# Attention and a routed feed-forward: token rows gathered by inverted places, expert results scattered to a row per token and choice, five shared tiles moved behind the routed ones

### Which function is being tuned?

```python
def _swiglu(x, wg, wu, wd):
    return jax.nn.silu(x @ wg) * (x @ wu) @ wd
# attention, per batch of 256 queries
k_proj = jnp.einsum('bkd,qd->bkq', key, W_k) + b_k
scores = einsum('bqd,bkd->bqk', query, k_proj) + log(cell_mask) + log(seq_mask)[:, None, :]
x = x + einsum('bqd,od->bqo', softmax(scores) @ value, W_o) + b_o
# feed-forward on xf = layernorm(x)
xn = layernorm(xf) * ln_scale + ln_bias
probs = softmax(xn @ gate_w.T)
tk_probs, tk_idx = top_k(probs, 2)
w = one_hot_sum(tk_probs / (sum(tk_probs) + EPS), tk_idx)     # (2048, 8)
out = _swiglu(xf, sWg, sWu, sWd)
for e in range(8):
    out = out + w[:, e:e + 1] * _swiglu(xf, Wg[e], Wu[e], Wd[e])
return x + out
```

### What was edited?

- Token rows (the normalised x) are stored to a DRAM array `xrows` as the attention produces them. VectorE builds one-hot arrays of each choice's lane and tile; 32 accumulating matmuls invert the places, which gives for every expert slot the row to gather and the row to write. GpSimd gathers each expert tile's rows by an indirect DMA. The pad rows are no longer written; weights and numbers no longer travel with the rows.
- Expert results are scattered, without adding, to `ybuf`, a row for each token and choice. At the end they are loaded back, scaled by the weights and added to the residual and shared result in SBUF, and the output is stored once.
- Eleven shared tiles run ahead of the expert tiles and five behind them.
- The first eight expert tiles belong to experts 0 to 7 in order, whatever the routing; only the 31 others read the table. So the weight chunks of the later experts are split while the first expert tiles run. In the attention, chunks are split at steps 2, 4 and 6 (one each, by ScalarE and GpSimd) in place of five at steps 0 to 2 (by ScalarE and VectorE). Chunks 0 to 16 get their low part on GpSimd, for which ScalarE passes over them twice; 17 to 26 on VectorE.
- The gate preparation and its matmuls move from behind attention steps 0 and 1 to behind steps 2 and 4; some early loads change order; loops over batches and shared tiles are unrolled.

```diff
+CHUNKS = 3 * (E + 1)
+ATTN_CHUNKS = {2: 0, 4: 1, 6: 2}
+POOL_CHUNKS = 17
+EXPERT_CHUNKS = {0: (17, 18), 1: (19,), 2: (20, 21), 3: (22,), 4: (23, 24), 5: (25,), 6: (26,)}
+SHARED_CHUNKS = {0: (3, 4), 1: (5,), 2: (6,), 3: (7,), 4: (8, 9), 5: (10,), 6: (11,), 7: (12,), 8: (13, 14), 9: (15,), 10: (16,)}
+S0 = 11
+S1 = T - S0
+COMBINED = {2: range(0, 2), 3: range(2, 5), 4: range(5, 8)}
+LAST_COMBINED = 8
...
 # SyncE
+            def store_rows(c):
+                sp.wait_ge(xf_ready, c + 1)
+                sp.dma_start(xrows[c * S:(c + 1) * S, :].rearrange("(t p) d -> p t d", p=P), xf_rows(c)[:, :, :]
+                             ).then_inc(rows_stored[c % 2], 16)
...
+            for k in range(4):
+                sp.wait_ge(y_sent[k], 16 * ((ET - k + 3) // 4))
+            sp.wait_ge(d_done, S0 + ET)
+            for t in range(T):
+                sp.dma_start(yb[t], yb_v[t]).then_inc(y_loaded[t], 16)
+            for t in range(T):
+                sp.wait_ge(out_ready, t + 1)
+                sp.dma_start(out_v[t], x1[:, t, :]).then_inc(out_stored, 16)
...
 # GpSimd
-                        pool.indirect_dma_start(dispatch, bass.IndirectOffsetOnAxis(pos[k][:, t:t + 1], 0),
-                                                rows[:, t, :], None).then_inc(rows_sent[2 * k + half], 16)
...
-                pool.wait_ge(y_ready, i + T + 1)
-                at_least(pool, added, 16 * i)
-                alone(pool, pool_passed)
-                pool.indirect_dma_start(out, bass.IndirectOffsetOnAxis(tok[:, q:q + 1], 0), y[q], None,
-                                        compute_op=ALU.add).then_inc(added, 16)
...
+            def gather(i):
+
+                if i >= 4:
+                    pool.wait_ge(tg_done, i - 3)
+                pool.indirect_dma_start(xg[i % 4], None, xrows, bass.IndirectOffsetOnAxis(g_idx[:, i:i + 1], 0)
+                                        ).then_inc(xg_loaded[i % 4], 16)
+
+            def scatter(i):
+
+                pool.wait_ge(y_ready, S0 + i + 1)
+                pool.indirect_dma_start(ybuf, bass.IndirectOffsetOnAxis(s_idx[:, i:i + 1], 0), y[i % 4], None
+                                        ).then_inc(y_sent[i % 4], 16)
+
+            pool.wait_ge(pool_split, 14)
+            pool.wait_ge(pads_written, 16)
+            for q in range(2):
+                pool.wait_ge(rows_stored[q], 16 * B // 2)
+            pool.wait_ge(idx_ready, 1)
+            for i in range(4):
+                gather(i)
+            for c in range(14, POOL_CHUNKS):
+                split_lo(c)
+            for i in range(ET):
+                if i >= 1 and i + 3 < ET:
+                    gather(i + 3)
+                scatter(i)
+            for t in range(T):
+                pool.wait_ge(y_scaled, t + 1)
+                pool.wait_ge(first_added, t + 1)
+                pool.tensor_tensor(x1[:, t, :], x1[:, t, :], yb[t][:, 1, :], ALU.add).then_inc(out_ready, 1)
...
 # VectorE
             step(0, 0)
+            step(1, 1)
+            step(2, 0)
             gates()
-            step(1, 1)
...
+            def hot_lanes(k):
+
+                some = slice(k * T, (k + 1) * T)
+                dve.tensor_tensor(hot_lane[:, some, :], over_slots(lane[:, :], T), over_lanes(pos_lo[:, some], P),
+                                  ALU.is_equal).then_inc(hot_ready, 1)
...
+            for s, part in enumerate((logits, choices, places, positions, hot_tiles, lambda: hot_lanes(0),
+                                      lambda: hot_lanes(1), slots), 2):
+                shared(s, part)
...
+            for j in range(S1):
+                n = S0 + ET + j
+                h_low(n - 1)
+                h_mul(n, n % 2)
+                if j >= 1:
+                    y_shared(S0 + j - 1, n - 1)
+                for t in COMBINED.get(j, ()):
+                    add_first(t)
+            h_low(FT - 1)
+            for t in range(LAST_COMBINED, T - 1):
+                add_first(t)
+            y_shared(T - 1, FT - 1)
+            add_first(T - 1)
...
 # TensorE
+            def find_slots():
+
+                pe.wait_ge(hot_ready, 3)
+                for j in range(TOP_K * T):
+                    i = pe.matmul(bank[6][:, D:D + ET], hot_lane[:, j, :], hot_tile[:, j, :],
+                                  start=(j == 0), stop=(j == TOP_K * T - 1))
+                i.then_inc(inv_done, 1)
...
+            for s in range(5, S0 - 1):
+                shared(s, s, lambda: h_trans(s - 1))
+                if s == 9:
+                    find_slots()
+                down(s - 1, w_shared)
```

More of the change, by code:

```diff
@@ L33, with buffer_of, loads_of, last_in @@
 SX, SW, SG, SH = 2.0 ** 8, 2.0 ** 6, 2.0 ** 8, 4.0
[L36 to L40, removed]
+CHUNKS = 3 * (E + 1)
[7 more added lines that the diff above has]
+LAST_COMBINED = 8
+FT = T + ET
+def buffer_of(c):
+    return c % 4 if 4 <= c < 14 else c % 2
+def loads_of(c):
+    return sum(buffer_of(k) == buffer_of(c) for k in range(c + 1))
+def last_in(c):
+    return max((k for k in range(c) if buffer_of(k) == buffer_of(c)), default=None)
 def at_least(eng, sem, count):
@@ L80, in xattn_moe_kernel @@
         desc = sb("desc", [P, E, T])
-        tile_no = sb("tile_no", [1, ET, E], BF16)
+        tile_no = sb("tile_no", [1, ET - E, E], BF16)
+        lane = sb("lane", [P, P], F16)
+        tile_i = sb("tile_i", [P, ET], F16)
+        code = sb("code", [P, TOP_K, T], F16)
+        first_slot = sb("first_slot", [P, E])
+        pad_code = sb("pad_code", [P, 1])
+        hot_lane = sb("hot_lane", [P, TOP_K * T, P], F16)
+        hot_tile = sb("hot_tile", [P, TOP_K * T, ET], F16)
         tiny = sb("tiny", [P, 1])
         x1 = sb("x1", [P, T, D])
-        rows = sb("rows", [P, T, ROW])
+        xfb = [sb(f"xf{i}", [P, QT, D]) for i in range(2)]
         xt = sb("xt", [P, T, 2, DC, P], F16)
@@ L123, in xattn_moe_kernel @@
         rinv = sb("rinv", [P, QT])
-        xg = [slot[i][:, 0:ROW] for i in range(4)]
+        xg = [slot[i][:, 0:D] for i in range(4)]
         g_act = slot[4]
@@ L133, in xattn_moe_kernel @@
         y = [slot[8 + i // 2][:, (i % 2) * D:(i % 2 + 1) * D] for i in range(4)]
-        tok = sb("tok", [P, 4], U32)
+        yb = [two(w_hi[:, 3 * CH + i * 2 * I:3 * CH + (i + 1) * 2 * I].bitcast(F32)) for i in range(T)]
         def et(i):
@@ L150, in xattn_moe_kernel @@
         posf = small[:, 3:5, :]
[L151 to L154, removed]
+        pos_int = sb("pos_int", [P, 3, TOP_K * T], I32)
+        pos_lo = sb("pos_lo", [P, TOP_K * T], F16)
+        pos_hi = sb("pos_hi", [P, TOP_K * T], F16)
+        slot_f = slot[14][:, 0:8 * ET].rearrange("p (a i) -> p a i", a=8)
+        g_idx = sb("g_idx", [P, ET], U32)
+        s_idx = sb("s_idx", [P, ET], U32)
+        te_cmp = slot[13][0:1, 0:(ET - E) * E].rearrange("p (i e) -> p i e", e=E)
+        te_f = slot[13][0:1, 320:320 + 2 * (ET - E)].rearrange("p (a i) -> p a i", a=2)
+        te = sb("te", [1, ET - E], I32)
         wk_in, wo_in, cols_in, bo_in = sem("wk_in"), sem("wo_in"), sem("cols_in"), sem("bo_in")
@@ L286, in loads @@
[L286 to L320, removed]
@@ L339, in _ @@
[L339 to L349, removed]
@@ L364, in _ @@
[L364 to L369, removed]
+            sp.dma_start(xrows[N:N + P, :], pad_row).then_inc(pads_written, 16)
+            for b in range(B):
+                if b + 2 < B:
+                    load_x(b + 2, b % 2)
+                    load_dk(b + 2, b % 2)
+                if b >= 2:
+                    store_rows(b - 2)
+                if b + 2 < B:
+                    load_xq(b + 2, b % 2)
+                    load_mask(b + 2, b % 2)
+                    load_seq(b + 2, b % 2)
+                if b == 4:
+                    load_chunk(2)
+                if b == 5:
+                    load_chunk(3)
+                if b == 6:
+                    sp.wait_ge(gb_summed, 1)
+                    load_chunk(6)
@@ new lines, in _ @@
+            load_chunk(4)
+            sp.wait_ge(s_masked, B)
+            load_chunk(7)
+            store_rows(B - 2)
+            load_chunk(5)
+            store_rows(B - 1)
+            for c in range(8, CHUNKS):
+                load_chunk(c)
+            for k in range(4):
[6 more added lines that the diff above has]
+                sp.dma_start(out_v[t], x1[:, t, :]).then_inc(out_stored, 16)
@@ L425, in _ @@
             residual(0, 0)
[L426 to L438, removed]
@@ L478, in _ @@
-            for i in range(ET - 2, ET):
-                add_rows(i, i % 4)
-            pool.wait_ge(added, 16 * ET)
+            for b in range(B - 1):
+                masks(b + 1, (b + 1) % 2)
+                residual(b + 1, (b + 1) % 2)
+                if b in ATTN_CHUNKS:
+                    split_lo(ATTN_CHUNKS[b])
+            pool.iota(first_slot[:, :], pattern=[[P, E]], base=0, channel_multiplier=0,
+                      allow_small_or_imprecise_dtypes=True).then_inc(consts_made, 1)
@@ L485, in _, with split_hi @@
```

(139 more changed lines are left out.)

337 lines of the change are left out of this document (142 added, 195 removed).

### Where does the old version spend its time?

The page is one execution under the profiler, slowest core; times in us unless marked ns, Lnnn a source line. Parts: engine busy times, 40 slices in busy tenths (PEclk is TensorE's granted clock), DMA queues, the critical chain, the costliest instruction groups (busy, mean ns, idle before and its releaser), DMA issues.

```text
span 387.5 us, 7486 instructions
## 1 busy us (share of the span) xinstructions
PE 327.2 (84%) x2040; PEld 225.2 (58%) x2041; DVE 206.1 (53%) x485; ACT 167.3 (43%) x333; POOL 163.6 (42%) x127
## 2 busy tenths in 40 slices
PE   3459869998787899782499999999999999999950
PEld 3348658886454565441366666666666666666630
DVE  3556998987569986774043443443334434433420
ACT  2406635647685376462034344333443433334420
POOL 1836757652422267877103333333333333333331
PEclk9959999999899999999599999999999999999995
DMA  7855944611545579982313333334333333433221
GB/s 228 285 195 148 273 125 136 198 62 56 203 135 180 169 241 311 292 316 106 104 44 65 57 54 54 54 57 63 57 66 56 54 54 54 58 62 57 27 29 14
DMA packets 35087, 46.48 MB, mean 120 GB/s; under 512 B 3440, under 2 KB 30592, under 8 KB 35072
## 3 DMA queue, kind: packets, MB, share of 16 engines
q1 hardware_dynamic: 27920, 36.95, 31.2%
q0 software_dynamic: 7152, 9.34, 14.8%
HBM read 29.42 MB, written 16.86 MB: 119 GB/s over the span
## 4 chain that ended last, share of the span: by engine, by line
DMA 43%; PE 17%; issue 12%; DVE 11%; POOL 10%; ACT 3%; SPq 1%; POOLq 1%; DVEq 0%; ACTq 0%
DMA out_dram<-work,tok 37%; POOL dispatch L458 9%; PE bank L1025 9%; PE bank L1109 5%; DVE w_parts L667 2%; DMA stage<-in_experts_dram 2%; DMA dispatch<-pad_row 1%; DMA seq_log<-work 1%; PE bank L1126 1%; PE bank L1034 1%; PE bank L1018 1%; DMA wk<-in_wk_t_dram 1%; DMA dispatch<-rows,pos 1%; DVE rows L733 1%; DVE work L932 1%
## 5 line engine op out<-in xcount | busy, mean ns | idle before, releaser
L1109 PE MATMUL bank<-w_parts,work 128*128 (+1 forms) x1128 | 183.7, 318 | 9.3 <-DVE work L832 9.3
L1109 PEld LDWEIGHTS bank<-w_parts,work 128*128 128x128 f16 x1128 | 110.1, 98 | 77.0 <-DVE work L832 10.7
L470 POOL DMA_INDIRECT out_dram<-work,tok x39 | 60.5, 1552 | 132.8 <-DMA out_dram<-work,tok 114.5
L832 DVE TENSOR_TENSOR work<-bank,work 128x512 f16<-128x512 f32 x55 | 37.9, 689 | 63.4 <-ACT work L577 63.3
L589 ACT ACTIVATE work<-bank 128x256 f32<-128x256 f32 x39 | 14.9, 383 | 81.1 <-PE bank L1109 81.1
L1109 PE MATMUL bank<-w_parts,xt 128*128 128x512 f16 x192 | 45.5, 387 | 0.0
L572 ACT ACTIVATE work<-bank 128x512 f32<-128x512 f32 x55 | 32.8, 597 | 29.2 <-PE bank L1109 29.1
L458 POOL DMA_INDIRECT dispatch<-rows,pos x32 | 37.4, 1170 | 17.2 <-issue 8.8
L827 DVE SCALAR_TENSOR_TENSOR work<-bank,work 128x512 f32<-128x512 f32 x55 | 39.9, 725 | 4.1 <-PE bank L1109 2.9
L577 ACT ACTIVATE work<-bank 128x512 f16<-128x512 f32 x55 | 32.7, 594 | 16.5 <-PE bank L1126 11.5
L1126 PE MATMUL bank<-ident,work 128*128 128x128 f32 x220 | 33.7, 276 | 2.3 <-DVE work L827 2.3
(11 more groups left out here) (140 smaller groups left out, 326.7 us busy)
## 6 DMA issues: line engine op xcount, KB each, us to landing
stage<-in_experts_dram SPq DMA_DIRECT2D x19, 512.0 KB, 5.9
dispatch<-pad_row SPq DMA_DIRECT2D x8, 645.0 KB, 5.0
work<-dispatch SPq DMA_DIRECT2D x39, 129.0 KB
work<-in_experts_dram SPq DMA_DIRECT2D x8, 512.0 KB, 5.5
work<-in_ctx_dk_dram SPq DMA_DIRECT2D x8, 256.0 KB, 3.8
work<-in_x_dq_dram SPq DMA_DIRECT2D x8, 256.0 KB, 3.7
x<-in_x_dram SPq DMA_DIRECT2D x8, 256.0 KB, 5.4
work<-in_cell_mask_dram SPq DMA_DIRECT2D x8, 256.0 KB, 4.3
```

The source lines that it names most:

```text
L470: pool.indirect_dma_start(out, bass.IndirectOffsetOnAxis(tok[:, q:q + 1], 0), y[q], None, compute_op=ALU.add).then_inc(added, 16)
L832: dve.tensor_tensor(h_lo, bank[4][:, :], h_hi, ALU.subtract).then_inc(hlo_ready, 1)
L1109: i = pe.matmul(dst, a, w[:, part, :], start=(j == 0 and m == 0), stop=(j == n - 1 and m == 2))
```

### How fast was the old version?

| | |
|---|---|
| time, median of 3 | 390.99 us (390.59 to 393.38) |
| profiled execution: own time / span | 389.45 / 387.5 us |
| PE busy | 327.2 us (84%) |
| DVE / ACT / POOL busy | 206.1 / 167.3 / 163.6 us |
| granted TensorE clock, mean | 0.951 |
| DMA | 46.48 MB, 120 GB/s over the span |
| largest shares of the chain that ended last | DMA 43%, PE 17%, issue 12%, DVE 11%, POOL 10% |
| scatter of token rows (POOL DMA_INDIRECT, L458) | x32, 37.4 us busy |
| accumulating scatter of results (POOL DMA_INDIRECT, L470) | x39, 60.5 us busy, 132.8 us idle before them |

### What was predicted before the run?

TensorE was taken as fully busy in the expert stage, so gains came from its gaps: 6 + 9 + 2 + 4, about 21, plus 3 for shared pipeline waits, 24 of 391, giving 367 us, range 354 to 380.

### Faster or slower?

Change in run time: +1.7%.

The changed kernel takes 395.53 us (394.13 to 396.79) against 390.79 us for the kernel before in the same runs: a ratio of 1.0167, 95% interval 1.0124 to 1.0211. It is slower, by 1.7%. The profiled execution has a span of 395.0 us after 387.5.

What follows compares the result with a forecast made beforehand.

Steps and rivals of the forecast that it cites:

- ScalarE's double pass together with the one-hot arrays: In the shared tiles: 3 us lost to ScalarE passing twice over chunks and VectorE building one-hot arrays.
- The shared tiles: Shared tiles had waited on weight loads late in the stage: 5 us back, less 3 for one-hot arrays and double pass.
- The drain: Before the first expert tile: 12.4 us wait for scattered rows becomes about 4 of stall plus 2 of inverting matmuls, net 6.
- The expert tiles: In the expert stage TensorE is always busy, 4.55 us a tile, so removing the accumulating scatters' chain shortens nothing.
- The strongest way to be slower: GpSimd's queue handles each tile's gather and scatter in sequence, 7.6 against 4.55 us: near 486 us; slower given 0.05.
- The attention: TensorE's 9.5 us wait for gate preparation moves behind later steps and five chunk splits leave VectorE's first steps: 9 back.
- The end: The 13 us after TensorE finishes fall to about 9, with result loads 1 late: net 3 to 4 us saved.

### Why was the prediction wrong?

The prediction was 367 us, faster by 24; the kernel became slower, 395.53 against 390.79 us.

**The main cause.** But for 3 us, for ScalarE's double pass together with the one-hot arrays, the load and split of the expert weights were left out of the sum, and they set the time of the stretch behind the attention. With the 24 expert chunks neither loaded nor split, the kernel took 366.37 us, a ratio of 0.9442 to the kernel before against 1.0167: some 28 us. Before the change this work cost little that could be seen, as the chain of the kernel before ran through something else (start, us, what):

```profile
138.18 1.88 POOL dispatch L458
...
184.89 2.46 DMA dispatch<-rows,pos
187.52 2.06 DMA work<-dispatch
```

while VectorE ended its last split earlier:

```profile
175.95 1.23 DVE L667 SCALAR_TENSOR_TENSOR w_parts<-stage,w_parts 128x1024 f32 x1 [0.41 <-ACT w_parts L490]
```

GpSimd's 32 scatters of token rows, one behind the other, set the time from 138 us to the first expert tile, and the splits of the last 16 chunks lay beside them. This is read from the trace; no run left the splits out of the kernel before. The change took the scatters away and the splits came to light: 14 chunks beside eleven shared tiles and ten more beside the first seven expert tiles, on engines that work in order and serve the tiles too. That the run without the chunks lands on the predicted time is in part luck: against the kernel before, its tiles 0 to 18 and its attention gained 18.0 and 9.9 us where 11 and 9 had been counted, while its tiles 18 to 47 lost 4.8 where nothing was counted and its end lost 0.9 where 4 were to be gained.

**The shared tiles, the step that failed most.** The prediction gave 5 us back here and took 3 for the one-hot arrays and the double pass. Measured, tiles 0 to 10 took 67.37 instead of 55.43 us, 11.9 more; without expert chunks they took 54.87. The double pass was the wrong suspect: without ScalarE's second pass the kernel took 396.61 us, no change. GpSimd's low parts were a right one: without them tiles 0 to 18 took 112.49 us instead of 120.99, 8.5 less (the kernel took 383.81 us, but 3.5 us of that gain lie in later tiles, beside which none are made). While such a pass of 2.13 us runs, operations of VectorE that read both inputs from SBUF and are issued beside it end only with it (a routing operation took 2.18 us, and 0.29 with the passes left out); those that read one from TensorE's banks keep their time (0.67 us). The Trainium skill (SBUF — State Buffer, "SBUF: two separate sides") says that VectorE with two SBUF inputs and GpSimd lock a shared port pair for a whole instruction; the durations of 2.18 and 0.29 us agree with it. TensorE then waited 3.6 us for that operation, and its granted clock was 0.50 from 116 to 122 us. With the low parts on VectorE at the same places tiles 0 to 18 took 114.96 us (the kernel 389.48), so 6 of the 8.5 us are the price of the engine chosen. Of the other 19 us of the chunks' cost in these tiles, the runs do not separate the loads from ScalarE's first pass and VectorE's low parts of the later chunks.

**The drain.** The prediction turned the 12.4 us wait for scattered rows into 4 us of stall and 2 us of inversion. The inversion is cheap (32 matmuls in 0.97 us), and without expert chunks TensorE waited 1.1 us for the first gathered rows. But the first expert tile came 13.78 us after the last shared one ahead of it, 9.2 too many: the load of one chunk waited for a GpSimd pass that stood behind the four first gathers, and ScalarE waited 6.25 us in order for that chunk before it turned to the rows. With that one pass moved ahead of the gathers this step took 7.05 us and the kernel 392.41, 3 less. The next seven tiles took 39.84 us, 8 more than at 4.56 each; with the gather one tile earlier they took 35.59 and without expert chunks 32.35, so both chunks and gathers fill them.

**The expert tiles.** That taking the accumulation chain away would shorten nothing was right; that nothing would lengthen them was a second step that failed. From tile 18 to 47 they took 138.12 instead of 132.10 us. Two limits lie on each other. Each turn of TensorE's loop shows 0.5 to 0.7 us of issue. And the gather of a tile is issued behind an earlier tile's scatter: with the loop unrolled, a late one landed 5.4 us after that tile's result when 5.0 were left. The loop unrolled alone gave nothing (395.28 us, with 137.95 from tile 18 to 47), since the gather then set the pace; the gather one tile earlier alone gave 390.15 us, but mostly ahead of these tiles (136.42); both together gave 386.19, with 132.13 us from tile 18 to 47. Putting the down products first in the loop made it worse (399.76 us). Why the loop of the kernel before turns without a gap was not settled. Without GpSimd's low parts, where all expert tiles read the high part twice, the loop of the changed kernel turned without a wait for issue as well. The Trainium skill (Runtime: NRT & Kernel Launch, "Instruction fetch mechanics") says that a taken branch whose target is not among the pages at hand makes the sequencer fetch that page first. The traces do not show this as the cause: from 205 to 345 us, with seven turns in them, the instruction queues moved 3 packets in the changed kernel and 10 with the loop unrolled.

**The strongest way to be slower,** gathers and scatters one behind the other at the pace of the accumulations, near 486 us, did not happen: a gather was 0.97 us of GpSimd and a scatter 1.05, and both fitted in a tile. A small form of it did: the order of the two on one engine took the gather's lead.

**The attention** came out as forecast: 9 us for the gate preparation and the fewer early splits, 8.1 measured at the first shared tile. No run undid the parts alone; that is read from the two traces.

**The end** was forecast 3 to 4 us shorter and is 0.85 longer. From the last silu to the end it is 19.83 us against 18.98. The loads of the results reach 353 GB/s and come in time; but seven additions on VectorE, 0.82 us each, stand between the last down product and the last shared result, and GpSimd's 16 additions take 0.85 us each. No run changed this.

In sum, of 395.0 against 387.5 us of span: attention 8.1 less, tiles 0 to 10 11.9 more, tiles 10 to 18 2.3 less, tiles 18 to 47 6.0 more, the five shared tiles behind 0.95 less, the end 0.85 more.

### What carries over to other kernels?

When a change takes a wait away, list the work that ran unseen in it or in the stretch around it, engine by engine, and ask where it will run now; leave that work out in a run before trusting the gain. A transfer's lead is not how many buffers it has but what stands ahead of it in the issuing engine's order: count from the last event that the issue waits for, to the use. Where two small limits lie on each other, taking one away shows little or nothing, and neither is cleared by that.

### What did the runs show of the hardware?

A turn of TensorE's loop shows 0.5 to 0.7 us of issue in the changed kernel, 0.8 to 1.2 with the down products first, and no wait of its matmuls in the kernel before, with four tiles in each. An indirect gather of 128 rows of 1 KB landed 2.8 us after its issue in the median in the expert tiles of the changed kernel (2.7 to 3.8), beside 0.97 us of GpSimd. A VectorE operation with two inputs from SBUF took 2.18 us beside a GpSimd pass and 0.29 without; and a GpSimd pass issued while such a VectorE operation of 2.28 us ran took 3.62 us instead of 2.13. TensorE's granted clock fell to 0.50, the level of 1.2 GHz, before the stall of 6 us: TensorE had been busy for 0.95 us between 151 and 154 us, and 12 products from 153.60 us took 2.74 us instead of 1.47. It was 0.50 again from 162 to 167 us, when work came back, and 1.00 from 168 us, so that the 24 products that followed took 5.71 us instead of 4.06.
